# Four replication banks, column-grouped sums and a split softmax aggregation in a four-layer graph network

### What is the reference?

```python
def _L1(nfeat, src, dst, etype, ...):           # second layer: attention by edge type
    e = el[src] + er[dst] + rel_w[etype]        # el, er: nfeat @ head_w, nfeat @ tail_w
    e_max = jax.ops.segment_max(e, dst, num_segments=n)
    e_exp = jnp.exp(e - e_max[dst])
    denom = jax.ops.segment_sum(e_exp, dst, num_segments=n)
    a = e_exp / denom[dst]
    return jax.ops.segment_sum(a[:, None] * nfeat[src], dst, num_segments=n)

def _L3(p, idx_i, idx_j, basis, ...):           # fourth layer: pairs; idx_i = src, idx_j = dst
    p1 = jnp.tanh(p @ pp_W + pp_b)
    h = jnp.concatenate([p1[idx_i], p1[idx_j]], axis=-1) @ pi_W1 + pi_b1
    h = (h @ pi_W2).reshape(-1, H, N_BASIS)
    i1 = jnp.einsum('ecb,eb->ec', h, basis)     # 8 basis values per edge
    i2 = jnp.tanh(i1 @ ii_W + ii_b)
    return p.at[idx_i].add(i2)
```

### Which lines change?

The pair pass uses four replication banks (the results of the contraction and of its way back now share one bank), so all four replications stand together. The halves of a group's 384 columns are laid contiguously, the way back is made by two full transposes and one half pair, and the sums of the three tiles of a group go to three column groups of TensorE and stay three separate sums, stored and loaded separately and added at the end. In the softmax, two one-column steps become tensor_scalar with a scalar operand, the aggregation of a chunk is split into 13 and 12 tiles with a transpose of the next chunk between them, and GpSimd issues five records after a product where it issued six.

```diff
-SOFT_PUTS = 6
+SOFT_PUTS = 5
...
-        self.slot_out = dram("slot_out", [GWINS * GW, D])
+        self.slot_out = dram("slot_out", [GROUPS, GWINS * GW, D])
...
-    RINGS, TERMS = 4, 3
+    RINGS, TERMS, MIDDLE = 4, 3, NT // 2 + 1
...
-                    for t in range(NT):
+                    for t in tiles:
...
-                    mm.then_inc(summed, 1)
+                    if t == NT - 1:
+                        mm.then_inc(summed, 1)
...
-                for c in range(NT + 2):
+                for c in range(NT + 3):
                     if c < NT:
                         turn_top(c)
+                    if 2 <= c <= NT + 1:
+                        aggregate(c - 2, range(MIDDLE, NT))
+                    if c < NT:
                         widen_shift(c)
-                    if c >= 2:
-                        turn_out(c - 2)
+                    if c >= 3:
+                        turn_out(c - 3)
                     if 1 <= c <= NT:
-                        aggregate(c - 1)
+                        aggregate(c - 1, range(MIDDLE))
...
-                    v.tensor_tensor(best[:, b], best[:, b], ends[:, c, 1:2], ALU.add).then_inc(based, 1)
+                    v.tensor_scalar(best[:, b], best[:, b], ends[:, c, 1:2], None, ALU.add).then_inc(based, 1)
                     v.wait_ge(based, c + 1)
-                    v.tensor_tensor(shift[:, b], ends[:, c, 1:2], best[:, b], ALU.subtract).then_inc(shift_set, 1)
+                    v.tensor_scalar(shift[:, b], best[:, b], ends[:, c, 1:2], -1.0, ALU.subtract, ALU.mult
+                                    ).then_inc(shift_set, 1)
...
-        y = st.sb("y", [GW, GWINS, D])
-        rep = [st.bank(f"rep{r}")[:, 0:GC] for r in range(3)]
+        y = st.sb("y", [SIDE, GWINS, D])
+        rep = [st.bank(f"rep{r}")[:, 0:GC] for r in range(4)]
...
-        y_ps = st.bank("y")[:, 0:GG * D]
-        turn_ps = st.bank("turn")[:, 0:GG * D].rearrange("p (i c) -> p i c", i=GG)
-        out_ps = st.bank("out")[0:GW, 0:D]
+        y_bank = st.bank("y")
+        y_ps = y_bank[:, 0:GG * D]
+        turn_ps = y_bank[:, GG * D:2 * GG * D].rearrange("p (i c) -> p i c", i=GG)
+        out_ps = st.bank("out")[0:SIDE, 0:D]
...
+        HALF = GC // 2
+
+        def tile(x, i):
+
+            if i == GG - 1:
+                return x.rearrange("p (a e) -> p a e", a=2)[:, :, P:HALF]
+            return x[:, i * HALF:i * HALF + P]
+
+        def like(x, i):
+
+            return x.rearrange("p (a e) -> p a e", a=2) if i == GG - 1 else x
...
-                def replicate(k, rs):
-
-                    for r in rs:
-                        n = 4 * k + r
-                        if n >= 3:
-                            pe.wait_ge(z_set, n - 2)
-                        pe.matmul(rep[n % 3], pick[r * GW:(r + 1) * GW, :], bas[r * GW:(r + 1) * GW, k % 2, :], start=True,
+                def replicate(k):
+
+                    for r in range(4):
+                        if k >= 1:
+                            pe.wait_ge(z_set, 4 * (k - 1) + r + 1)
+                        pe.matmul(rep[r], pick[r * GW:(r + 1) * GW, :], bas[r * GW:(r + 1) * GW, k % 2, :], start=True,
                                   stop=True).then_inc(rep_done, 1)
...
                     if k >= 1:
-                        pe.wait_ge(i2t_set, k)
+                        pe.wait_ge(i2_set, k)
                     for c in range(4):
-                        of = z[:, k % 2, c, :].rearrange("p (i a e) -> p a i e", i=GG, a=2)
                         for a_ in range(2):
-                            mm = pe.matmul(y_ps[a_ * D:(a_ + 1) * D, :], core.w_z[:, c, :], of[:, a_], start=(c == 0),
-                                           stop=(c == 3))
+                            mm = pe.matmul(y_ps[a_ * D:(a_ + 1) * D, :], core.w_z[:, c, :],
+                                           z[:, k % 2, c, a_ * HALF:(a_ + 1) * HALF], start=(c == 0), stop=(c == 3))
...
-                    for i in range(GG):
-                        for a_ in range(2):
-                            rows = slice(a_ * D, (a_ + 1) * D)
-                            mm = pe.matmul(turn_ps[rows, i, :], i2t[rows, k % 2, i * D:(i + 1) * D], core.ident[rows, rows],
-                                           start=True, stop=True)
-                    mm.then_inc(turned, 1)
+                    pe.matmul(turn_ps[:, 0:2, :].rearrange("p i c -> p (i c)"), i2t[:, k % 2, 0:P], core.ident[:, :], start=True,
+                              stop=True, is_transpose=True)
+                    pe.matmul(turn_ps[0:D, 2, :], i2t[0:D, k % 2, P:HALF], core.ident[0:D, 0:D], start=True, stop=True,
+                              is_transpose=True)
+                    pe.matmul(turn_ps[D:P, 2, :], i2t[D:P, k % 2, P:HALF], core.ident[D:P, D:P], start=True, stop=True
+                              ).then_inc(turned, 1)
...
-                        mm = pe.matmul(out_ps, hot[:, w % 2, t, :], i2[:, k % 2, i, :], start=(t == 0), stop=(t == GTILES - 1))
+                        mm = pe.matmul(out_ps[i * GW:(i + 1) * GW, :], hot[:, w % 2, t, :], i2[:, k % 2, i, :],
+                                       start=(g == 0), stop=(g == GROUPS - 1))
...
                     if k < KS:
-                        replicate(k, range(3))
+                        replicate(k)
                     if 1 <= k <= KS:
                         contract(k - 1)
                     if k >= 2:
                         aggregate(k - 2)
-                    if k < KS:
-                        replicate(k, range(3, 4))
...
-                v.tensor_tensor(core.x[:, :, :], core.x[:, :, :], got[:, :, :], ALU.add).then_inc(step, 1)
-                v.wait_ge(step, 2)
+                for g in range(GROUPS):
+                    v.tensor_tensor(core.x[:, :, :], core.x[:, :, :], got[:, g, :, :], ALU.add).then_inc(step, 1)
+                    v.wait_ge(step, g + 2)
```

More of the change, by code:

```diff
@@ L2013, in widen_shift, with aggregate @@
                               ).then_inc(shift_wide, 1)
-                def aggregate(c):
+                def aggregate(c, tiles):
                     pe.wait_ge(weighed, c + 1)
@@ L3014, in layers @@
     if dense:
-        with nc.sbuf_tensor("slot_sums", [ET, NT, D], F32) as got:
+        with nc.sbuf_tensor("slot_sums", [ET, GROUPS, NT, D], F32) as got:
             slot_pairs(core, got)
@@ L3306, in store @@
                     sp.wait_ge(out_done, hi)
-                    sp.dma_start(core.slot_out.rearrange("(w j) c -> j w c", j=GW)[:, lo:hi, :], y[:, lo:hi, :]
-                                 ).then_inc(stored, 16)
+                    for i in range(GROUPS):
+                        sp.dma_start(core.slot_out[i].rearrange("(w j) c -> j w c", j=GW)[:, lo:hi, :],
+                                     y[i * GW:(i + 1) * GW, lo:hi, :]).then_inc(stored, 16)
                 def load(i):
                     lo, hi = blocks(i), blocks(i + 1)
-                    sp.wait_ge(stored, 16 * (i + 1))
-                    sp.dma_start(got[:, lo:hi, :], core.slot_out[lo * ET:hi * ET, :].rearrange("(t p) c -> p t c", p=ET)
-                                 ).then_inc(loaded, 16)
+                    sp.wait_ge(stored, 16 * GROUPS * (i + 1))
+                    for g in range(GROUPS):
+                        sp.dma_start(got[:, g, lo:hi, :], core.slot_out[g, lo * ET:hi * ET, :].rearrange(
+                            "(t p) c -> p t c", p=ET)).then_inc(loaded, 16)
                 core.wait_put(sp)
@@ L3332, in _ @@
                 load(len(CUTS) - 2)
-                sp.wait_ge(loaded, 16 * (len(CUTS) - 1))
+                sp.wait_ge(loaded, 16 * GROUPS * (len(CUTS) - 1))
             @block.gpsimd
@@ L3357, in turn_edges @@
                     for i in range(GG):
[L3358 to L3361, removed]
+                        t, eye = g * GG + i, like(core.identb[:, :], i)
+                        pe.matmul(tile(tr[0:SIDE, 0:GC], i), hot3[:, w % 2, t, :], eye, start=True, stop=True,
+                                  is_transpose=True)
+                        mm = pe.matmul(tile(tr[:, 512:512 + GC], i), split[:, w % 2, t, :, :].rearrange("p r s -> p (r s)"),
+                                       eye, start=True, stop=True, is_transpose=True)
                     mm.then_inc(tr_done, 1)
@@ L3373, in features @@
                     for i in range(GG):
[L3374 to L3377, removed]
+                        pe.matmul(tile(h_ps, i), far[:, w % AHEAD, g * GG + i, :], like(core.ident[:, :], i), start=True,
+                                  stop=False, is_transpose=True)
+                        mm = pe.matmul(tile(h_ps, i), near[:, w % RINGS, :], tile(spread[:, k % 2, :], i), start=False,
+                                       stop=True)
                     mm.then_inc(h_done, 1)
-                def replicate(k, rs):
-                    for r in rs:
-                        n = 4 * k + r
-                        if n >= 3:
-                            pe.wait_ge(z_set, n - 2)
```

(19 more changed lines are left out.)

### What does the profiler show before the change?

One profiled execution on the slowest core, in us unless ns is written; L12 is line 12 of the kernel. 1 busy time (PEld: TensorE's weight loads), 2 busy tenths in 40 slices (PEclk: granted clock), 3 DMA queues, 4 the chain that ended last, 5 costly groups with the idle time before them and its releaser, 6 DMA issues. The chain is left out here.

```text
span 5841.1 us, 107329 instructions
## 1 busy us (share of the span) xinstructions
PE 4431.9 (76%) x41206; PEld 2970.7 (51%) x41206; DVE 3089.2 (53%) x6008; ACT 1797.8 (31%) x4764; POOL 4094.0 (70%) x3669
## 2 busy tenths in 40 slices
PE   1930899937888888837777777488675899999997
PEld 1930788824555555512222222266574566666665
DVE  4940999924666666512222222488411666666665
ACT  0000444423444444411111111121101444444443
POOL 0676899867777777577777777188770777777773
PEclk9975999958999999955555555588796999999999
DMA  3101334334555555332232322133393221212111
GB/s 75 28 5 35 117 139 152 134 83 124 138 138 138 138 138 137 96 57 52 54 64 52 64 54 62 55 102 103 136 383 99 57 57 53 56 53 55 53 54 39
DMA packets 327063, 529.55 MB, mean 91 GB/s; under 512 B 195966, under 2 KB 226748, under 8 KB 310406
## 3 DMA queue, kind: packets, MB, share of 16 engines
q1 hardware_dynamic: 196663, 308.81, 16.5%
q0 software_dynamic: 128512, 213.37, 16.3%
q10 hardware_dynamic: 1386, 0.58, 0.0%
HBM read 411.46 MB, written 110.39 MB: 89 GB/s over the span
## 5 line engine op out<-in xcount | busy, mean ns | idle before, releaser
L216 POOL DMA_INDIRECT edge_rows<-edge_rec,slot x825 | 1013.6, 1229 | 354.8 <-issue 242.0
L3343 POOL DMA_INDIRECT slot_far<-far_rows,slot_rec x882 | 894.8, 1014 | 426.6 <-issue 246.7
L2656 POOL DMA_INDIRECT one_src_rows<-one_rows,win_src x882 | 859.2, 974 | 275.9 <-issue 268.6
L2356 POOL DMA_INDIRECT head_src_rows<-head_rows,win_src x882 | 839.6, 952 | 272.1 <-issue 256.4
L3531 DVE TENSOR_TENSOR slot_z<-slot_ps_rep,slot_hid 128x384 f32<-128x384 f32 x1176 | 601.1, 553 | 421.6 <-PE slot_ps_rep L3386 421.6
L1900 PE MATMUL dense_ps_made<-dense_cell,dense_row 128*128 128x250 f32 x2500 | 548.1, 377 | 24.9 <-POOL dense_cell L1883 15.6
L2376 PE MATMUL head_ps_m<-ident,head_src_rows 128*128 128x128 f32 x1764 | 355.8, 288 | 227.6 <-DMA head_src_rows<-head_rows,win_src 225.2
L1900 PEld LDWEIGHTS dense_ps_made<-dense_cell,dense_row 128*128 128x128 f32 x2500 | 468.7, 190 | 104.1 <-ACT dense_full L1914 36.0
L2507 DVE TENSOR_TENSOR head_pos<-head_ps_m,head_small 128x384 f32<-128x384 f32 x588 | 300.5, 553 | 360.3 <-ACT head_small L2455 347.2
L3397 PE MATMUL slot_ps_y<-slot_z,w_z 128*64 128x192 f32 x4704 | 448.5, 333 | 0.2 <-DVE slot_z L3531 0.2
L2675 PE MATMUL one_ps_m<-ident,one_src_rows 128*128 128x128 f32 x294 | 139.4, 474 | 368.7 <-DMA one_src_rows<-one_rows,win_src 368.7
(11 more groups left out here) (353 smaller groups left out, 9339.3 us busy)
## 6 DMA issues: line engine op xcount, KB each, us to landing
gcn_share<-dense_ew SPq DMA_DIRECT2D x50, 1562.5 KB, 15.4
dense_ew<-dense_full SPq DMA_DIRECT2D x25, 1562.5 KB, 5.6
dense_rel<-dense_full SPq DMA_DIRECT2D x25, 1562.5 KB, 9.5
soft_share<-dense_rel SPq DMA_DIRECT2D x25, 1562.5 KB, 6.6
head_rel_b<-win_rel SPq DMA_DIRECT2D x98, 288.0 KB
one_rel_b<-win_rel SPq DMA_DIRECT2D x98, 288.0 KB, 3.5
head_src_rows<-head_rows,win_src POOLq DMA_INDIRECT x882
one_src_rows<-one_rows,win_src POOLq DMA_INDIRECT x882
```

What stands on the lines that cost most here:

```text
L216: pool.indirect_dma_start(self.edge_rows, bass.IndirectOffsetOnAxis(ap=self.slot[:, t:t + 1], axis=0), self.edge_rec[:, t, :], None, bound ...
L2356: pool.indirect_dma_start(src_rows[:, s, t, :], None, rows, bass.IndirectOffsetOnAxis(ap=core.win_src[:, w, t:t + 1], axis=0)).then_inc(ro ...
L2656: pool.indirect_dma_start(src_rows[:, s, t, :], None, core.one_rows[t % GROUPS % 2], bass.IndirectOffsetOnAxis(ap=core.win_src[:, w, t:t + ...
L3343: pool.indirect_dma_start(far[:, s, t, :], None, core.far_rows, bass.IndirectOffsetOnAxis(ap=rec[:, w % RECS, t, 0:1], axis=0)).then_inc(r ...
```

### What were the times without the change?

| what | value |
|---|---|
| time, median of 3 runs | 5842.64 us (5841.92 to 5843.71) |
| profiled execution: its own time | 5843.02 us |
| profiled execution: span, instructions | 5841.1 us, 107329 |
| busy TensorE, its weight loads | 4431.9 us (76%), 2970.7 us (51%) |
| busy VectorE, ScalarE, GpSimd | 3089.2 us (53%), 1797.8 us (31%), 4094.0 us (70%) |
| mean granted TensorE clock | 0.822 |
| 3865 to 4157 us (softmax): busy TensorE, VectorE, GpSimd, granted clock | 237.65, 246.68, 258.60 of 292 us, 0.83 |
| 4500 to 5700 us (pair pass): busy TensorE, VectorE, GpSimd, granted clock | 1092.97, 771.45, 844.67 of 1200 us, 0.98 |

### What was predicted before the run?

The prediction took GpSimd's gathers to bound the pair pass, and GpSimd's product and records to set the softmax chunk. Its terms: 5842.6 - 105 - 25 + 7 + 6 = 5725 us, between 5690 and 5770.

### What happened to the run time?

New time over old: 0.9736, so faster.

The changed kernel takes 5685.69 us (median of 4 runs, 5682.64 to 5689.51) against 5842.28 us before in the same session (5836.02 to 5843.71): a ratio of 0.9736, 95% interval 0.9724 to 0.9748, so 156.6 us or 2.6% less.

| stretch, by starts of rows in the two traces | before, us | after, us | difference | forecast |
|---|---|---|---|---|
| to the first reduction after the softmax | 4182.39 | 4151.92 | -30.5 | -25 |
| from there to the first reduction after the convolution | 238.9 | 240.8 | +1.9 | 0 |
| from there to the first gather of the pair pass | 111.7 | 120.6 | +8.9 | +7 |
| first gather to the last feature transpose | 1274.2 | 1130.9 | -143.3 | -105 |
| from there to the end | 33.9 | 43.5 | +9.6 | +6 |

What follows compares the result with a forecast made beforehand.

Steps and rivals of the forecast that it cites:

- the price of a gather: Pair pass: a gather costs GpSimd 1014 ns and 0.28 us of issue.
- nine take 11.65 us a window: Pair pass: nine gathers on GpSimd, each 1014 ns and 0.28 us of issue, take 11.65 us a window.
- I expect 11.75 us a window, bounded by gathers: Pair pass: gathers set a window of 11.75 us, 98 x 1.16 = 114 us off, about 105 after end losses.
- TensorE's saving of 0.65 us per group: Pair pass: fourth replication 0.25, way back 0.25 and sums 0.15 us less, so a group takes 3.43 instead of 4.08 us.
- TensorE's stall for VectorE's split of the basis: Pair pass: the split comes relatively later, so the stall once a window grows from 0.68 to 1 us.
- the forecast's TensorE sum: Pair pass: three groups of 3.43 us and a stall of 1 us make 11.3 us a window on TensorE.
- The forecast loss of 10 us at the ends of the pair pass: Pair pass: the first and last window no longer hide behind TensorE, which takes some 10 us from the saving.
- 25 of the 38 us of the records: Softmax: one record of 1.51 us fewer in 25 chunks gives 38 us; 25 counted, VectorE and TensorE being nearly as full.
- The two added costs: Pair tables: 25 records return later, some 7 us; at the end: two more additions and more transfers, 6 us.
- The rival: Pair pass: TensorE at half clock in a third of windows, 300 us more, kernel near 6020 us; chance of slower 0.04.

### Why was the prediction wrong, and where it was right?

The kernel went from 5842 to 5686 us, and the main cause is TensorE's order of work in the pair pass: a window of three groups fell from 12.91 to 11.42 us. Over 98 windows that is 143 of the 153 us by which the profiled span fell; the other stretches (-30.5, +1.9, +8.9 and +9.6 us) come to -10 us together. With the fourth replication bank taken back alone, the pair pass grew by 94 us and the kernel took 0.9894 of the old time instead of 0.9736; with the column groups of the sums taken back alone it grew by 36 us (0.9786). The forecast was 5725 us in a range from 5690 to 5770. The direction and the stage were right; the price of a gather, and with it what bounds the window, was not.

- The step that failed: "nine take 11.65 us a window", hence "I expect 11.75 us a window, bounded by gathers", 105 us off the pair pass. Measured: 11.42 us, set by TensorE and its wait for VectorE, and 143 us off. The 1014 ns mean of a gather in the kernel before was taken as its price. It was not: with GpSimd waiting for practically nothing but its issue, the mean was 965 ns in an 11.42 us window of the changed kernel and 1007 ns in an 11.80 us window of the kernel with one column group. The mean follows the window. The trace shows how. When VectorE's one-hot comparison (1.05 us, two inputs in on-chip memory) began 0.15 us before a gather, the gather took 1.71 us; when it began 0.40 us before, 1.47 us; when 0.75 us before, 1.12 us; the common gather takes 0.95.

The meeting in the kernel before:

```profile
4977.45 1.05 DVE L3493 TENSOR_TENSOR slot_hot<-slot_third,slot_rec 128x864 bf16<-128x864 f32 x1
...
4977.60 1.71 POOL L3343 DMA_INDIRECT slot_far<-far_rows,slot_rec  x1 [0.30 <-issue]
```

in the kernel with one column group (start, length, engine, line):

```profile
5002.86 1.05 DVE L3506 TENSOR_TENSOR slot_hot<-slot_third,slot_rec 128x864 bf16<-128x864 f32 x1
5003.26 1.47 POOL L3361 DMA_INDIRECT slot_far<-far_rows,slot_rec  x1 [0.30 <-issue]
```

and in the changed kernel:

```profile
4978.06 1.05 DVE L3509 TENSOR_TENSOR slot_hot<-slot_third,slot_rec 128x864 bf16<-128x864 f32 x1
...
4978.81 1.12 POOL L3363 DMA_INDIRECT slot_far<-far_rows,slot_rec  x1 [0.30 <-issue]
```

This holds beyond three examples. In the last two kernels 97 gathers each began in the first 0.9 us of a comparison, one in nearly every window, and each of them ended 1.86 to 1.90 us after that comparison's start, wherever in it it began. Those that began before a comparison and ran into it were not lengthened (0.95 us at most). So the meeting ties GpSimd's nine gathers to VectorE's comparison once a window. Nine common gathers without a meeting would take 9 x (0.947 + 0.305) = 11.27 us, an estimate from the median gather and the issue between two; the meeting adds about what the window has left over, 0.17 us at 11.42 and 0.52 us at 11.80. GpSimd's wait is hidden in the duration of one gather, where no list of waits shows it.

The page SBUF - State Buffer of the Trainium skill, section "Who interferes with whom", has a rule that bears on this: a VectorE instruction with two SBUF inputs contends with a GpSimd instruction that reads SBUF, and the port pair that the two share is an exclusive lock. A gather reads its row numbers from SBUF (`slot_rec` in its rows). The trace agrees: 0.76 us were added where 0.90 us of the comparison were left, and 0.17 where 0.30 were left.

- Whether gathers bound the window was half right. With eight gathers a window instead of nine the pair pass kept its length within 1.7 us, so TensorE, with its wait for VectorE, still sets it. With half of the contraction left out TensorE waited for rows and the pair pass was 2.5 us longer, not shorter: the gathers' own window was 11.44 us there. The next engine stood where the forecast looked for it, but 0.2 us lower, and TensorE came to rest just on it.
- TensorE's saving of 0.65 us per group (0.25 for the fourth replication, 0.25 for the way back, the transposes that turn ScalarE's result to be summed, 0.15 for the sums) was too high; 0.43 was measured, from 4.08 to 3.65 us a group. The fourth replication gave its 0.26 us, the sums 0.21 instead of 0.15, and the way back took 0.05 us more instead of 0.25 less: from the last feature matmul in front of it to the next transposes TensorE's order takes 0.64 us with twelve small records (4977.38 to 4978.02) and 0.69 us with four, one of them 128x128 (4978.20 to 4978.89). Fewer records were not less time. No run put the way back to its old form alone, so this is read from the order of time only:

```profile
4977.38 0.22 PE L3377 MATMUL slot_ps_h<-slot_spread,slot_near 96*128 96x128 bf16 x1
...
4978.02 0.26 PE L3359 MATMUL slot_ps_tr<-identb,slot_hot 128*96 128x128 bf16 x1
```

before, where the twelve records start at 4977.53, and in the changed kernel

```profile
4978.20 0.22 PE L3397 MATMUL slot_ps_h<-slot_spread,slot_near 96*128 96x128 bf16 x1
...
4978.26 0.28 PE L3424 MATMUL slot_ps_y<-ident,slot_i2t 128*128 128x128 f32 x1
...
4978.47 0.24 PE L3426 MATMUL slot_ps_y<-ident,slot_i2t 64*64 64x64 f32 x1
...
4978.64 0.33 PE L3428 MATMUL slot_ps_y<-ident,slot_i2t 64*64 64x64 f32 x2
...
4978.89 0.26 PE L3379 MATMUL slot_ps_tr<-identb,slot_hot 128*96 128x128 bf16 x1
```

- TensorE's stall for VectorE's split of the basis, once a window, was let grow from 0.68 to 1 us; it fell to 0.46. The forecast saw the split come "relatively later", but VectorE's fourth product no longer waits for the lone replication (0.59 us of VectorE's time before), so from the replications to the next window's transposes the third group takes 3.70 us instead of 4.35. Two errors of opposite sign, 3 x 0.22 too low and 0.54 too high, left the forecast's TensorE sum at 11.3 us. That it is close to the 11.42 measured is luck.
- The price of a gather held two errors of opposite sign as well. The issue between two gathers was put at 0.28 us, a mean that counts gathers delayed by another wait as if they had none; it is 0.305. The gather itself was put at 1.014 us where 0.965 was measured.
- The forecast loss of 10 us at the ends of the pair pass was not there: 98 x 1.49 = 146 us against 143 measured.
- The softmax was right in its reason, that GpSimd's product and its records (indirect stores) set a chunk: with six records put back alone a chunk returned from 14.06 to 15.33 us and the kernel was 20 us slower. 25 of the 38 us of the records were counted; 30.5 came. The discount for VectorE and TensorE being nearly as full was too careful.
- The two added costs were right in kind and a little low. The 25 records that moved into the tables of the fourth layer: that stretch grew by 8.9 us (7 forecast), and with six records a chunk put back alone it was 112.7 us, against 111.7 before the change and 120.6 after. The extra transfers and additions at the end: 9.6 us (6 forecast); with the sums in one column group, and so one store, load and addition, the end took 35.9 us, against 33.9 and 43.5.
- The rival, TensorE waiting for gathers at half clock for 300 us more, did not come: in the changed kernel TensorE waited only 1.6 us for rows from 4560 to 5560 us, and the granted clock was 1.00 (2.4 GHz) there. Where the clock did fall, in one run, it cost far less. With half of the contraction left out, TensorE did wait for rows, the granted clock was 0.90 in the same stretch, and 27 of 95 windows ran at a lowered clock and took 14.0 us in the mean. The pair pass still lost only 2.5 us, because the other windows took 10.4 us and GpSimd gathered on meanwhile.

### What carries over to other kernels?

A mean duration taken from an engine that has slack is not its floor: it may hold waiting for another engine, here a VectorE instruction, that shrinks when the schedule gets tighter. Nor does an engine that never waits by the list have to be the one that sets the pace: here its wait stood inside one instruction's duration. Take the common duration and the meetings apart, or measure the floor by relieving the engine that bounds. And where an order of work has one group whose end another engine sets, count a saving only in the groups where it lies outside that engine's chain.

### What did the runs show of the hardware that was not expected?

- Three replications of 32 rows each let the contraction start after 0.27 us, and four as well (4974.43 to 4974.70 us before, 4979.36 to 4979.63 after): in four different row groups the fourth cost nothing. The page TensorEngine Tiling (Array Packing) of the Trainium skill, section "Key Properties", says that tiles operate independently and that different tiles can load and multiply in parallel; the traces agree with 0.27 us for either.
- A wait for GpSimd's product moved from one VectorE instruction of the softmax to another. Before, the one-column addition of two on-chip operands took 1807 ns in the mean; written with a scalar operand it takes 215 ns, but the 125x125 scaling two steps later went from 286 to 2025 ns. One line of each, in the groups views of 3865 to 4157 us before

```profile
L2074 DVE TENSOR_TENSOR soft_best<-soft_best,soft_ends 125x1 f32<-125x1 f32 x19 | 34.3, 1807 | 0.6
```

and of 3865 to 4125 us after:

```profile
L2085 DVE TENSOR_SCALAR soft_diag<-ident,soft_shift 125x125 f32<-125x125 f32 x19 | 38.5, 2025 | 0.7
```

In the order of time the scaling started at 4009.07 us and took 1.36 us, to 4010.43, and GpSimd's product, 5.71 us from 4004.63, ended at 4010.34: it waited out that product. In the kernel before, 24 of the 25 additions began during a product and ended within 0.03 us of its end, and no scaling began during one; in the changed kernel 24 of the 25 scalings began during a product, and all of these ended within 0.1 us of its end.
